# Linear attention with routed experts: both rows of a pair handled in one 1024-column pass, and a new order of the step

## What was changed

The transposed tiles of a pair lie in two neighbouring PSUM banks. `high` and `rest` now take both at once, 1024 columns each, and their semaphores (s_T, s_hi, s_lo) count pairs instead of tiles. The eight transposes of pair s + 1 open TensorE's step, where four stood after each half of the step. The squares of a pair are taken one step later, and so is its second add, which now opens VectorE's step, followed by both statistics; the copy of qT opens ScalarE's step, and GpSimd waits for whole pairs.

```diff
--- before.py
+++ after.py
@@ -114,7 +114,8 @@
         lg = sb("lg", [P, LG], F32)
         lgp = lg[:, 0:(NPAIR + LAG) * LW].rearrange("p (s c) -> p s c", c=LW)
 
-        bank = [pb(f"bank{i}", [P, 512], F32) for i in range(2)]
+        x_banks = pb("x_banks", [P, 2 * 512], F32)
+        bank = [x_banks[:, i * 512:(i + 1) * 512] for i in range(2)]
         q_banks = pb("q_banks", [P, 3 * 512], F32)
         bank += [q_banks[:, i * 512:(i + 1) * 512] for i in range(3)]
         bank += [pb(f"bank{i}", [P, 512], F32) for i in range(5, 8)]
@@ -385,7 +386,7 @@
                 for i in range(2):
                     k = 2 * q + i
                     if k >= 4:
-                        pool.wait_ge(s_T, k - 3)
+                        pool.wait_ge(s_T, q - 1)
                     nc.gpsimd.tensor_scalar(y0[:, k % 4], xr[:, q % RING, i], m[:, i:i + 1], r[:, i:i + 1],
                                             ALU.add, ALU.mult).then_inc(s_y, 1)
                 nc.gpsimd.tensor_tensor(sd0[:, 2 * q:2 * q + 2], v, r, ALU.mult).then_inc(s_sd, 1)
@@ -528,10 +529,10 @@
             act.wait_ge(s_setup_pe, 5)
             nc.scalar.activation(woT[:, E:E + NA2], bank[4][:, 0:NA2], ACT.Copy).then_inc(s_setup_a, 1)
 
-            def high(q, i):
-                k = 2 * q + i
-                act.wait_ge(s_T, k + 1)
-                nc.scalar.activation(y_hi[:, k % 4], p_xT[i][:, :], ACT.Copy).then_inc(s_hi, 1)
+            def high(q):
+                act.wait_ge(s_T, q + 1)
+                nc.scalar.activation(y_hi[:, 2 * q % 4:2 * q % 4 + 2].rearrange("p i e -> p (i e)"), x_banks[:, :],
+                                     ACT.Copy).then_inc(s_hi, 1)
 
             def square(m, i):
                 k = 2 * m + i
@@ -569,26 +570,25 @@
                 act.wait_ge(s_qt, s + 1)
                 nc.scalar.activation(qT[:, s % RING].rearrange("p t n -> p (t n)"), p_qT16, ACT.Copy).then_inc(s_qc, 1)
 
-            high(0, 0)
-            high(0, 1)
+            high(0)
             for s in range(NPAIR + LAG):
                 m = s - LAG
                 a1, a2 = s < NPAIR, m >= 0
+                if 1 < s <= NPAIR + 1:
+                    copy_qT(s - 2)
+                if m > 0:
+                    square(m - 1, 0)
                 if s + 1 < NPAIR:
-                    high(s + 1, 0)
-                if a2:
-                    square(m, 0)
+                    high(s + 1)
+                if m > 0:
+                    square(m - 1, 1)
                 if a1:
                     qkv_high(s)
                 logits(s, a1, a2)
                 if s % PB == 1 and PB < s <= NPAIR + 1:
                     g_high(s // PB - 1, s)
-                if s + 1 < NPAIR:
-                    high(s + 1, 1)
-                if 0 < s <= NPAIR:
-                    copy_qT(s - 1)
-                if a2:
-                    square(m, 1)
+            for i in range(2):
+                square(NPAIR - 1, i)
 
 
             act.wait_ge(s_var1, 1)
@@ -729,10 +729,11 @@
                     dve.wait_ge(s_bn, 2 * q + i + 1)
                     nc.vector.bn_aggr(mvx[:, 2 * q + i], stats[:, q % 2, i]).then_inc(s_mv, 1)
 
-            def rest(q, i):
-                k = 2 * q + i
-                dve.wait_ge(s_hi, k + 1)
-                nc.vector.tensor_tensor(y_lo[:, k % 4], p_xT[i][:, :], y_hi[:, k % 4], ALU.subtract).then_inc(s_lo, 1)
+            def rest(q):
+                i = slice(2 * q % 4, 2 * q % 4 + 2)
+                dve.wait_ge(s_hi, q + 1)
+                nc.vector.tensor_tensor(y_lo[:, i].rearrange("p i e -> p (i e)"), x_banks[:, :],
+                                        y_hi[:, i].rearrange("p i e -> p (i e)"), ALU.subtract).then_inc(s_lo, 1)
 
             def qkv_rest(s):
                 dve.wait_ge(s_lg, s + 1)
@@ -767,30 +768,27 @@
                 for i in range(2):
                     x_stats(q, i)
                 x_moments(q)
-            rest(0, 0)
-            rest(0, 1)
+            rest(0)
             for s in range(NPAIR + LAG):
                 m = s - LAG
                 g_step = s % PB == 1 and PB < s <= NPAIR + 1
                 if g_step:
                     energy(s // PB - 1)
+                if m > 0:
+                    add(m - 1, 1)
+                if s + 3 < NPAIR:
+                    x_stats(s + 3, 0)
+                    x_stats(s + 3, 1)
+                    x_moments(s + 3)
+                if s + 1 < NPAIR:
+                    rest(s + 1)
                 if m >= 0:
                     add(m, 0)
-                if s + 1 < NPAIR:
-                    rest(s + 1, 0)
-                if s + 3 < NPAIR:
-                    x_stats(s + 3, 0)
-                if m >= 0:
-                    add(m, 1)
                 if s < NPAIR:
                     qkv_rest(s)
                 if g_step:
                     g_rest(s // PB - 1, s)
-                if s + 1 < NPAIR:
-                    rest(s + 1, 1)
-                if s + 3 < NPAIR:
-                    x_stats(s + 3, 1)
-                    x_moments(s + 3)
+            add(NPAIR - 1, 1)
 
 
             chain = Chain(dve, s_dve)
@@ -1130,7 +1128,8 @@
                 pe.wait_ge(s_y, k + 1)
                 for c in range(CH):
                     ins = nc.tensor.transpose(p_xT[i][:, c * P:(c + 1) * P], y0[:, k % 4, c * P:(c + 1) * P], ident[:, :])
-                ins.then_inc(s_T, 1)
+                if i == 1:
+                    ins.then_inc(s_T, 1)
 
             def project(s, i):
 
@@ -1138,7 +1137,7 @@
                 if i == 0 and s >= 2:
                     pe.wait_ge(s_lg, s - 1)
                     pe.wait_ge(s_ql, s - 1)
-                pe.wait_ge(s_lo, k + 1)
+                pe.wait_ge(s_lo, s + 1)
                 o = p_qkv[s % 2][:, NA2 + i * NC:NA2 + (i + 1) * NC]
                 w = slice(i * X, i * X + NC)
                 for c in range(CH):
@@ -1208,6 +1207,10 @@
                 g_step = s % PB == 1 and PB < s <= NPAIR + 1
                 if s % PB == 2 and PB < s <= NPAIR + 2:
                     pe.wait_ge(s_g9, s // PB)
+                if s + 1 < NPAIR:
+                    pe.wait_ge(s_lo, s + 1)
+                    for i in range(2):
+                        transpose(s + 1, i)
                 for i in range(2):
                     if a1:
                         ins = project(s, i)
@@ -1219,8 +1222,6 @@
                             g_product(s // PB - 1, s)
                     if a2:
                         attend(m, i)
-                    if s + 1 < NPAIR:
-                        transpose(s + 1, i)
                 if 0 < s <= NPAIR:
                     energy_and_qT(s - 1)
```

## What the kernel has to compute

```python
def attn(x, wq, wk, wv, wo):              # x: (8, 4096, 512), D = 64
    Q, K, V = x @ wq.T, x @ wk.T, x @ wv.T
    energy = jnp.einsum('bnd,bne->bde', K, V)
    context = jnp.einsum('bnd,bde->bne', Q, energy) * sqrt(3.0 / D)
    return jnp.einsum('bne,de->bnd', context, wo)

x = x + attn(layernorm(x), wq, wk, wv, wo)
x = x + ffn(layernorm(x), gate_w, experts)   # Sinkhorn gates, top-k rows of each expert, 512x512 products
```

## The kernel as it stood

| | before |
|---|---|
| median of 3 runs | 1238.84 us (1238.42 to 1239.02) |
| the profiled execution: time, span | 1239.8 us, 1238.0 us |
| PE (TensorE) busy in the span | 1003.5 us (81%) |
| DVE (VectorE) busy | 1031.0 us (83%) |
| ACT (ScalarE) busy | 706.8 us (57%) |
| POOL (GpSimd) busy | 621.0 us (50%) |
| mean granted TensorE clock | 0.879 |

### Profiler output for the unedited kernel

One profiled execution on the slowest core, in us unless ns is written; L12 is line 12 of the kernel. 1 busy time (PEld: TensorE's weight loads), 2 busy tenths in 40 slices (PEclk: granted clock), 3 DMA queues, 4 the chain that ended last, 5 costly groups with the idle time before them and its releaser, 6 DMA issues.

```text
span 1238.0 us, 26047 instructions
## 1 busy us (share of the span) xinstructions
PE 1003.5 (81%) x7741; PEld 742.3 (60%) x7742; DVE 1031.0 (83%) x2123; ACT 706.8 (57%) x1823; POOL 621.0 (50%) x1098
## 2 busy tenths in 40 slices
PE   7999999999999999998065522207859999999995
PEld 6988888888888888883022311106745555555552
DVE  5999999999999999998989777985436777777773
ACT  3567777777777777788333355101215565555552
POOL 7876666666666666660000000139025666666664
PEclk9999999999999999999577755655558999999997
DMA  5547777776767777766521000000014555555541
GB/s 175 155 141 250 240 237 249 230 250 228 252 226 253 239 241 245 234 205 275 200 69 68 0 0 0 1 0 0 0 50 134 169 168 162 165 168 170 166 153 47
DMA packets 59319, 192.39 MB, mean 155 GB/s; under 512 B 10462, under 2 KB 10462, under 8 KB 59232
## 3 DMA queue, kind: packets, MB, share of 16 engines
q1 hardware_dynamic: 42912, 143.30, 34.5%
q0 software_dynamic: 16320, 47.98, 12.0%
HBM read 103.43 MB, written 93.32 MB: 159 GB/s over the span
## 4 chain that ended last, share of the span: by engine, by line
DVE 48%; PE 28%; issue 12%; POOL 5%; ACT 3%; POOLq 1%; DMA 0%; ACTq 0%; DVEq 0%; SPq 0%
DVE y_pair L735 10%; DVE stats L725 10%; DVE big L746 9%; PE bank L1298 5%; DVE qkv L739 4%; POOL big L480 3%; PE q_banks L1340 2%; PE q_banks L1339 2%; PE q_banks L1341 2%; PE bank L1317 2%; PE bank L1341 2%; PE bank L1340 2%; PE bank L1339 2%; PE bank L1132 2%; DVE mvx L730 2%
## 5 line engine op out<-in xcount | busy, mean ns | idle before, releaser
L1146 PE MATMUL q_banks<-w_hi,y_pair 128*128 128x200 f16 x1024 | 258.3, 252 | 4.6 <-DVE g_lo L759 4.0
L1147 PE MATMUL q_banks<-w_lo,y_pair 128*128 128x200 f16 x1024 | 257.6, 252 | 0.0
L1148 PE MATMUL q_banks<-w_hi,y_pair 128*128 128x200 f16 x1024 | 257.6, 252 | 0.0
L541 ACT ACTIVATE squares<-big,mvx 128x512 f16<-128x512 f32 x256 | 186.3, 729 | 65.8 <-DVE big L746 65.8
L389 POOL TENSOR_SCALAR y<-big,nm,rs 128x512 f32<-128x512 f32 x256 | 194.8, 768 | 14.0
L534 ACT ACTIVATE y_pair<-bank 128x512 f16<-128x512 f32 x256 | 152.9, 597 | 65.0 <-PE bank L1132 65.0
L735 DVE TENSOR_TENSOR y_pair<-bank,y_pair 128x512 f16<-128x512 f32 x256 | 174.7, 682 | 10.5 <-ACT y_pair L534 10.3
L725 DVE BATCH_NORM_STATS2 stats<-big 128x6 f32<-128x512 f32 x256 | 174.8, 684 | 0.0
L1132 PE MATMUL bank<-ident,y 128*128 128x128 f32 x1024 | 155.1, 274 | 1.6 <-POOL y L389 1.3
L1132 PEld LDWEIGHTS bank<-ident,y 128*128 128x128 f32 x1024 | 126.1, 141 | 47.1 <-POOL y L389 3.2
L480 POOL DMA_INDIRECT big<-out_dram,idx_g x104 | 106.6, 1025 | 83.0 <-ACT idx_g L666 50.0
(11 more groups left out here) (259 smaller groups left out, 2554.2 us busy)
## 6 DMA issues: line engine op xcount, KB each, us to landing
big<-in_L_attn_x_dram SPq DMA_DIRECT2D x128, 512.0 KB, 4.4
out_dram<-big SPq DMA_DIRECT2D x128, 512.0 KB, 2.9
big<-in_L_ffn_experts_dram SPq DMA_DIRECT2D x8, 1024.0 KB, 5.2
big<-out_dram,idx_g POOLq DMA_INDIRECT x104, 3.4
out_dram<-big,idx_s POOLq DMA_INDIRECT x100, 2.8
big<-in_L_attn_wo_dram SPq DMA_DIRECT2D x2, 128.0 KB, 2.6
big<-in_L_attn_wq_dram SPq DMA_DIRECT2D x1, 128.0 KB, 2.5
big<-in_L_attn_wk_dram SPq DMA_DIRECT2D x1, 128.0 KB, 2.8
```

The lines of the kernel that those rows point to most:

```text
L541: nc.scalar.activation(squares[:, k % 4], xr[:, m % RING, i], ACT.Square, bias=mvx[:, k, 0:1], scale=-1.0, accum_out=ssq1[:, k:k + 1]).the ...
L1146: nc.tensor.matmul(o, y_hi[:, k % 4, f], w_hi[:, c, w], start=c == 0, stop=False)
L1147: nc.tensor.matmul(o, y_hi[:, k % 4, f], w_lo[:, c, w], start=False, stop=False)
L1148: ins = nc.tensor.matmul(o, y_lo[:, k % 4, f], w_hi[:, c, w], start=False, stop=c == CH - 1)
```

## On the chip

New time over old: 1.0419, so slower.

The changed kernel takes 1290.8 us in the median (1288.4 to 1293.6), against 1238.9 us (1238.4 to 1239.6): 4.2% slower (ratio 1.0419, 95% interval 1.0393 to 1.0445). 1270 us was forecast.

The account below looks back on a forecast made before the run. VectorE was taken as the limit in the attention stage's middle, with statistics waiting on reloads after the change. The sum was 1238.8 + 28 (reused slots) + 3 (first 18 steps) = 1270 us, range 1252 to 1284.

Parts of the forecast that it names:

- VectorE is the limit in the middle, 4.24 us a step: Attention stage's long middle: VectorE busy 98.95 of 100 us, instructions back to back, one step of a pair every 4.24 us.
- The wide rest saves about 0.07 us a step, 7 us in all: VectorE's middle: one 1024-column rest replaces two of 0.60 us, estimated step 4.17 us, saving 7 us over 110 steps.
- The statistics wait for the load, and a round of add, reload, statistics and add takes two steps: VectorE's reused slots: load lands 5.54 us after the add, statistics due at 4.76; two steps take 9.12 us.
- The price of a step that reuses a slot, 0.17 to 0.32 us, and 28 us for 104 of them: Middle: 104 pairs reusing a ring slot add 0.17 to 0.32 us each, 18 to 33 us; 28 entered the sum.
- The first 18 steps lose 3 to 4 us, at 0.2 us a step: Opening steps without adds: transposes await the whole wide rest, chain runs without overlap; estimated 0.2 us a step.
- The other side, loads landing in time because they are less crowded, for 1235 us: Middle: loads land before statistics are due, VectorE stays full, time 1235 us; chance of any faster result 0.11.

## Afterwards

### Why the prediction was right in its direction and wrong in its size

The main cause of the slowdown, from 1238.9 to 1290.8 us, is the late reload of the ring of x. In the new order the second add of a pair, which releases the store of that pair and, behind it, the load into the slot of the pair before, stands directly ahead of the statistics on VectorE, and the statistics one step later need that very load. They came due 4.8 us after the add, and the data were there 5.4 to 6.4 us after it in most steps. VectorE sat idle 39.5 us on that load in 62 waits, and TensorE behind it. With one more pair in the ring, all else of the change left in place, the wait was zero and the time 1241.0 us instead of 1290.8, while the same larger ring left the kernel before at 1239.3. With the ring as it was and only VectorE's order changed, so that the statistics stand ahead of the second add, the wait was zero as well, and the time 1249.0.

The direction and the mechanism were forecast; the time was put at 1270 us, and the loss came out at 52 us instead of 31.

- **VectorE is the limit in the middle, 4.24 us a step: right.** It was busy 98.95 of 100 us in the kernel before, and in the changed kernel with one more slot its step was 4.18 us, back to back.
- **The wide rest saves about 0.07 us a step, 7 us in all: right for a step, not for the sum.** Start to start it takes 1.11 us where two took 1.20, and with one more slot the whole step fell by 0.06. But 16 steps fell only from 70.2 to 69.7 us, since the two steps at a change of sequence got 0.4 us longer (11.24 against 10.82). The Trainium skill's page "VectorE: DVE Perf Modes", section "The TRN2 errata — SBUF-src ops pay a fixed extra latency per instruction", says that the latency of an SBUF source shows between instructions, so that a single large tile pays it once and many small ones pay it each. The trace agrees, with 0.09 us for the one instruction less; this one reads one source from SBUF and one from PSUM.
- **The statistics wait for the load, and a round of add, reload, statistics and add takes two steps: right.** The wait is in the trace just at that place; where a landing was quick the statistics start 5.4 us after the add, where 5.54 was worked out.
- **The price of a step that reuses a slot, 0.17 to 0.32 us, and 28 us for 104 of them: the step that failed.** Away from the changes of sequence such a step took 4.65 us in the mean, 0.41 more than before, which makes 43 us for 104; all steps from the 18th to the last, changes of sequence included, took 44.9 us more. The mis-sized term is the landing. I put the median of the kernel before, 4.4 us, at the upper end, the fastest, 4.1, at the lower, and took a value between. The 104 reloads of the changed kernel landed in 4.37 us in the median and 4.50 in the mean, 4.2 to 5.6. By an estimate from this trace (a round of 1.15 us to the issue, the landing, 0.02 to the statistics and 3.59 from them to the second add, over two steps), the median in every round gives 4.56 us a step and the mean 4.63; the 104 measured landings, put through the rounds one after another, give 4.66. So of the 15 us between 28 and 43, some 5 lie in going below the median, 7 in the median in place of the mean, and 3 in the unevenness: a late load is paid in full, and an early one brings nothing where the statistics are not yet due. The trace of the kernel before had this already: its reloads landed in 4.4 us in the median and 4.6 in the mean. Why the loads landed in 4.1 us in the median with one more slot, and in 4.4 with only VectorE's order changed, both at a step of 4.18 us, is not settled.
- **The first 18 steps lose 3 to 4 us, at 0.2 us a step: near in size, wrong in its shape.** They lost 4.8. The 0.2 us a step came from no row; it was 0.06 (1.0 us over 17 steps). The other 3.8 are paid once, at the opening: the first projection waits for the whole wide rest of pair 0 (2.2 us, of which 0.4 lie ahead of it) and then stands behind the eight transposes of pair 1 (1.8 us), where it had started right behind the rest of a single tile.
- **The other side, loads landing in time because they are less crowded, for 1235 us: it did not happen.** Fewer GB/s were moved (222 against 243 in 250 to 350 us), and the landing stayed at 4.4 us in the median.

The order within the pair of transfers shows in their landings. With the store issued first, as in the changed kernel, it lands in 2.9 us and the load in 4.4. With SyncE issuing the load ahead of the store, the load took 3.9 us and the store 4.8; each reload then waited for the store before it, and the kernel took 1330.4 us. The Trainium skill's page "DMA: Bandwidth & Descriptors", section "Queues, rings and completion order", says that on each DMA engine descriptors are consumed in ring order; the traces agree in that the second of the two 512 KB transfers lands later in both orders.

### What to carry to other kernels

When instructions change places around a ring of buffers, count the time from the instruction that releases a slot's reload to the one that needs the new contents, over all steps between, before and after, and set it against the issue and landing of the transfer. A distance of 7.9 us against 5.5 hid here behind an idle time of zero; 4.8 us cost 4%, and one more slot gave 49.8 of the 51.9 us back. Once a transfer is on the critical round, reckon with at least the mean of its landings and not with the median or the best: here the median gave 4.56 us a step, the mean 4.63, and 4.65 was measured.

### What the runs showed of the hardware that was not expected

- The order within a pair of 512 KB transfers issued 0.4 us apart decides which is late: the store took 2.9 us to land ahead of the load and 4.8 behind it, the load 4.4 behind and 3.9 ahead.
- The landing of the same load varied between 4.2 and 5.6 us over the steps of the changed kernel: 4.8 us in the mean where the step before the issue was short (below 4.3 us, 30 steps), 4.4 where it was long (4.6 or more, 65 steps). Under the steady steps of 4.24 us of the kernel before it varied as well, between 4.1 and 5.9 over 200 to 500 us.
- Putting two passes of 512 columns for one of 1024 cost 15 us with the ring of 25, where the instructions' own time makes about 8 (0.06 us in each of 128 steps); the rest lies at the changes of sequence and in the opening steps.
